# Head-norm squares in parts of 512, another order of a head's projections, and softmax bounds two steps later

## The edit

Four things. The squares of a head are no longer two operations over 2048 columns each, behind the last key eviction and behind the last query eviction; they are taken in parts of 512 columns (the key's rope part in two of 1024) right behind each eviction, and the norm matmuls wait for the count of parts. In a head's order of projections the rope queries go first by one group only (all four, for head 0, ahead of the key norm), the key norm comes before the nope queries; head 15 keeps its order. ScalarE takes the root of the bound three steps behind the query norm in place of one, and VectorE writes the bias four steps behind in place of two. The load of the rope keys is issued ahead of the fourth store of a head in place of after it, by the same condition on the scores.

```diff
@@ -159,9 +159,11 @@
     v = [("v", h, t) for t in range(4)]
     nk, nq = [("nk", h, 0)], [("nq", h, 0)]
     if h == 0:
-        order = kn + v[:2] + qn[:1] + nk + qn[1:] + qr + v[2:3] + nq + v[3:]
+        order = kn + v[:2] + qr + nk + qn + v[2:3] + nq + v[3:]
+    elif qr:
+        order = qr[:1] + kn + qr[1:] + nk + qn + v[:1] + nq + v[1:]
     else:
-        order = qr + kn + qn[:1] + nk + qn[1:] + v[:1] + nq + v[1:]
+        order = kn + qn[:1] + nk + qn[1:] + v[:1] + nq + v[1:]
     size = {"kn": (4, 216), "qn": (12, 216), "qr": (12, 216), "v": (16, 57), "nk": (8, 110),
             "nq": (8, 110)}
     return [(kind, at, t, *size[kind]) for kind, at, t in order]
@@ -326,10 +328,10 @@
             e.wait_ge(S["pj_pe"], 1)
             sync_load_kr(e, 1)
             for h in range(NH - 1):
-                if h >= 1:
-                    e.wait_ge(S["s_pe"], NS * h)
-                    sync_load_kr(e, h + 1)
                 for qg in range(4):
+                    if qg == 3 and h + 2 < NH:
+                        e.wait_ge(S["s_pe"], NS * (h + 1))
+                        sync_load_kr(e, h + 2)
                     sync_store_at(e, h, qg)
             e.wait_ge(S["pj_ev"], G_BASE[NH])
             for c in range(4):
@@ -632,7 +634,7 @@
                 elif kind == "qr":
                     e.wait_ge(S[f"wr{b}"], 16 * (whose // 2 + 1))
                 else:
-                    e.wait_ge(S["sq_rdy"], 2 * whose + (1 if kind == "nk" else 2))
+                    e.wait_ge(S["sq_rdy"], 14 * whose + (6 if kind == "nk" else 14))
             for k in range(first, end):
                 if kind == "kn":
                     m = e.matmul(PB(bank), B(A_W[b] + 128 * k, 128),
@@ -813,7 +815,7 @@
                     for num, kind, whose, part, _, end, size in FILL[h][n]:
                         if end == size:
                             dve_proj(e, num, kind, whose, part)
-                    if h + 1 < NH and n == min(NQ_STEP[h] + 2, NS - 1):
+                    if h + 1 < NH and n == min(NQ_STEP[h] + 4, NS - 1):
                         dve_bias(e, h + 1)
                     if st >= 1:
                         dve_gen(e, st - 1)
@@ -908,21 +910,26 @@
                     e.wait_ge(S["rq_rdy"], part + 1)
                 dst = B((A_QN if kind == "qn" else A_QR)[b] + 512 * part, 512)
                 e.tensor_tensor(dst, PB(bank), RSTQ(part), ALU.mult).then_inc(S["pj_ev"], 1)
-            for h in range(NH):
-                if num == place(h, "kn"):
-                    e.wait_ge(S[f"kr_in{h % 2}"], 16 * (h // 2 + 1))
-                    if h >= 1:
-                        e.wait_ge(S["pj_pe"], place(h - 1, "nq") + 1)
-                    dve_squares(e, A_KN[h % 2], A_KR[h % 2])
-                if num == max(place(h, "qn"), place(h, "qr") if h < NH - 1 else 0):
-                    e.wait_ge(S["pj_pe"], place(h, "nk") + 1)
-                    dve_squares(e, A_QN[h % 2], A_QR[(h // 2) % 2])
-
-        def dve_squares(e, nope, rope):
-            e.drain()
-            e.tensor_tensor(B(A_SQ, 2048), B(nope, 2048), B(nope, 2048), ALU.mult)
-            e.tensor_tensor(B(A_SQ + 2048, 2048), B(rope, 2048), B(rope, 2048),
-                            ALU.mult).then_inc(S["sq_rdy"], 1)
+            if kind == "kn":
+                h = whose
+                if part == 0 and h >= 1:
+                    e.wait_ge(S["pj_pe"], place(h - 1, "nq") + 1)
+                e.drain()
+                dve_square(e, 512 * part, A_KN[b] + 512 * part, 512)
+                if part == 2:
+                    e.wait_ge(S[f"kr_in{b}"], 16 * (h // 2 + 1))
+                if part >= 2:
+                    dve_square(e, 1024 * part, A_KR[b] + 1024 * (part - 2), 1024)
+            if kind == "qn":
+                if part == 0:
+                    e.wait_ge(S["pj_pe"], place(whose, "nk") + 1)
+                e.drain()
+                dve_square(e, 512 * part, A_QN[b] + 512 * part, 512)
+                dve_square(e, 2048 + 512 * part, A_QR[(whose // 2) % 2] + 512 * part, 512)
+
+        def dve_square(e, o, of, w):
+
+            e.tensor_tensor(B(A_SQ + o, w), B(of, w), B(of, w), ALU.mult).then_inc(S["sq_rdy"], 1)
 
         def dve_bound(e):
 
@@ -1061,7 +1068,7 @@
                     o, w = 128 * r, 512 - 128 * r
                     e.activation(B(A_P + 512 * (st % NP) + o, w), PB(st % 2, o, w), ACT.Exp,
                                  bias=F(F_NB + h % 2, 1), scale=SCALE).then_inc(S["exp_act"], 1)
-                    if h + 1 < NH and n == min(NQ_STEP[h] + 1, NS - 1):
+                    if h + 1 < NH and n == min(NQ_STEP[h] + 3, NS - 1):
                         act_bound(e, h + 1)
             for i in range(NTC + 2):
                 act_out_step(e, i)
```

## The computation

```python
q = rmsnorm(hidden_states @ q_a_w, q_a_ln_w) @ q_b_w
q = q.reshape(B, T, NUM_HEADS, HEAD_DIM)              # 128 "nope" + 64 "rope"
kv_raw = hidden_states @ kv_a_w
kv_latent = rmsnorm(kv_raw[..., :KV_LORA], kv_a_ln_w)
k_rope = kv_raw[..., KV_LORA:].reshape(B, T, NUM_KV_HEADS, QK_ROPE)
kv = (kv_latent @ kv_b_w).reshape(B, T, NUM_KV_HEADS, QK_NOPE + V_HEAD)
k_nope, v = kv[..., :QK_NOPE], kv[..., QK_NOPE:]
k = jnp.concatenate([k_nope, k_rope], axis=-1)
scores = jnp.einsum('bqhd,bkhd->bhqk', q, k) * scale
probs = jax.nn.softmax(jnp.where(causal, scores, min), axis=-1)
attn = jnp.einsum('bhqk,bkhd->bqhd', probs, v)
x = x + attn.reshape(B, T, NUM_HEADS * V_HEAD) @ o_w
x = x + ffn(layernorm(x))
```

## The kernel as it stood

| | before |
|---|---|
| median of 3 runs | 1613.12 us (1611.73 to 1613.23) |
| profiled execution, its own time | 1611.21 us |
| its span, slowest core | 1609.7 us (cores 1601.0 to 1609.7) |
| TensorE (PE) busy | 1473.0 us, 92% of the span |
| VectorE (DVE) busy | 685.7 us, 43% |
| ScalarE (ACT) busy | 557.7 us, 35% |
| mean granted TensorE clock | 0.985 to 0.988 |
| head 0's projections alone, 410 to 450 us | PE busy 31.77 of 40 us, granted clock 0.92 |

### Its profile

How to read it: one execution, slowest core, us unless ns; L and a number is a source line. 1 busy time by engine, 2 the same in 40 slices (tenths; PEclk the granted TensorE clock), 3 DMA queues, 4 the chain that set the end, 5 groups by cost and what they waited for, 6 DMA issues and landing times.

```text
span 1609.7 us, 28925 instructions; the slowest of 8 cores (1601.0 to 1609.7 us)
## 1 busy us (share of the span) xinstructions
PE 1473.0 (92%) x10057; PEld 789.1 (49%) x10057; DVE 685.7 (43%) x1281; ACT 557.7 (35%) x963; POOL 157.1 (10%) x345
## 2 busy tenths in 40 slices
PE   1979999999899999999999999999885999999997
PEld 1434444444355555555555555555552444444443
DVE  4353522334444344344344443443430555555554
ACT  2233311111145455545555555555562111111111
POOL 2000010000211110121111212101220000000000
PEclk9989999999999999999999999999997999999999
DMA  9932271000772111121201212011248244334212
GB/s 206 228 117 83 76 127 37 1 1 1 115 128 44 34 19 37 37 44 34 35 20 37 44 37 44 12 33 37 44 78 205 81 131 109 108 112 131 92 53 79
DMA packets 93066, 116.39 MB, mean 72 GB/s; under 512 B 70656, under 2 KB 74880, under 8 KB 86656
## 3 DMA queue, kind: packets, MB, share of 16 engines
q1 hardware_dynamic: 80880, 75.58, 16.1%
q0 software_dynamic: 12048, 38.94, 15.1%
HBM read 115.70 MB, written 29.36 MB: 90 GB/s over the span
## 4 chain that ended last, share of the span: by engine, by line
PE 83%; DMA 5%; DVE 5%; issue 2%; ACT 2%; DVEq 2%; SPq 0%; ACTq 0%
PE PS L518 19%; PE PS L649 15%; PE PS L597 14%; PE PS L670 6%; PE PS L692 6%; PE PS L672 6%; PE PS L579 4%; PE PS L616 4%; PE PS L638 3%; PE PS L643 2%; DMA attn_spill<-AB 2%; DMA AF<-kvln 2%; DVE AB L924 1%; DVE AB L923 1%; PE PS L654 1%
## 5 line engine op out<-in xcount | busy, mean ns | idle before, releaser
L1062 ACT ACTIVATE AB<-PS,AF 128x512 bf16<-128x512 f32 (+3 forms) x640 | 394.2, 623 | 313.7 <-PE PS L672 296.2
L518 PE MATMUL PS<-AB 128*128 128x512 bf16 x1536 | 335.4, 381 | 6.6 <-ACT AB L984 6.6
L649 PE MATMUL PS<-AB 128*128 128x512 bf16 x1152 | 312.1, 379 | 2.0 <-DVE AB L903 1.5
L597 PE MATMUL PS<-AB 128*128 128x512 bf16 x1024 | 235.4, 382 | 18.4 <-DMA AB<-attn_spill 18.4
L670 PE MATMUL PS<-AB 128*128 128x512 bf16 (+3 forms) x640 | 222.5, 348 | 26.0 <-ACT AB L1062 25.0
L518 PEld LDWEIGHTS PS<-AB 128*128 128x128 bf16 x1536 | 150.2, 98 | 187.6 <-issue 9.9
L692 PE MATMUL PS<-AB 128*128 128x129 bf16 x2176 | 229.5, 220 | 1.5 <-POOL AB L430 1.3
L692 PEld LDWEIGHTS PS<-AB 128*128 128x128 bf16 x2176 | 166.9, 98 | 128.3 <-issue 16.5
L672 PE MATMUL PS<-AB 128*128 128x512 bf16 (+3 forms) x640 | 222.4, 348 | 0.0
L910 DVE TENSOR_TENSOR AB<-PS,AB 128x512 bf16<-128x512 f32 x96 | 66.4, 691 | 249.8 <-PE PS L649 249.8
L430 POOL TENSOR_TENSOR AB<-AB 128x128 bf16<-128x128 bf16 x256 | 109.4, 433 | 634.2 <-ACT AB L1062 633.4
(11 more groups left out here) (100 smaller groups left out, 1089.4 us busy)
## 6 DMA issues: line engine op xcount, KB each, us to landing
AB<-x SPq DMA_DIRECT2D x32, 1024.0 KB, 8.1
out<-AB SPq DMA_DIRECT2D x15, 1024.0 KB, 5.0
AB<-wab POOLq DMA_DIRECT2D x24, 512.0 KB, 14.5
AB<-ow POOLq DMA_DIRECT2D x16, 512.0 KB, 22.9
attn_spill<-AB SPq DMA_DIRECT2D x64, 128.0 KB, 2.9
AB<-qbn POOLq DMA_DIRECT2D x16, 384.0 KB, 9.3
AB<-kvb POOLq DMA_DIRECT2D x16, 256.0 KB, 7.6
kr_spill<-AB SPq DMA_DIRECT2D x32, 128.0 KB, 2.0
```

Of the source, the lines that this page charges most:

```text
L518: m = e.matmul(PB(n % NBA), B(s + 128 * k, 128), B(HT(g, k), 512), start=(k == 0), stop=(k == 15), skip_group_check=True)
L597: m = e.matmul(PB(n % 3), B(P_AT[i % NA] + 128 * k, 128), B(ow_at(k) + 512 * g, 512), start=(k == 0), stop=(k == 15), skip_group_check=True)
L649: m = e.matmul(PB(bank), B(w + 128 * k, 128), QLAT(part, k), start=(k == 0), stop=(k == size - 1), skip_group_check=True)
L1062: e.activation(B(A_P + 512 * (st % NP) + o, w), PB(st % 2, o, w), ACT.Exp, bias=F(F_NB + h % 2, 1), scale=SCALE).then_inc(S["exp_act"], 1)
```

## A guess before measuring

TensorE was taken to bound the attention stage. Saving 39 of 41.1 us of waits, about 2 in head 0's wait and perhaps 1 from V eviction and clock gave 42: 1613 - 42 = 1571 us, range 1564 to 1583.

## On the chip

New time over old: 0.971, so faster.

The changed kernel takes 1566.38 us (median of 5 runs) against 1613.12 us: 46.7 us less, ratio 0.971 with a 95% interval of 0.9694 to 0.9725. In some executions of every kernel the cores of one die show a lower granted clock and the time is longer (1665.32 us is the changed kernel's longest), and all comparisons here leave those executions out.

A forecast was written before the change was run, and what follows sets the result against it.

The forecast's parts named there:

- TensorE as the bound, its waits as the prize: Attention stage, 450 to 1180 us: TensorE busy 687.16 of 730 us; two waits make up 41.1 of 42.8 idle, 39 saved.
- The late bound: Scores' wait for an exponential, 21.4 us in 14 pieces: two steps later, the bound's product meets ScalarE roughly as it arrives.
- The cut squares: Query norm's wait, 19.7 us in 16 pieces: two small squares, about 0.8 us for 2.4, covered by the V group.
- Head 0: Ahead of the stage: head 0's own wait of 2.6 us falls by about 2; V eviction and reduced clock may give 1.
- What was to remain: Of the 41.1 us of TensorE's two waits in the attention stage, 2 us were expected to stay.
- The rival: Key squares between evictions make TensorE wait for banks; 2.8 us in each of 15 heads ends at 1613; called unlikely, same 0.03.

## Review

### Why the prediction was right

The forecast was 1571 us, within 1564 to 1583; 1566.38 was measured. The saving was put at 42 us and was 46.7. The mechanism held; the misses are of size, and some of them cancel. Below, "stage" is the stretch from the first score matmul of head 0 to the last of head 15, and head 14 is the one during which head 15 is projected.

- **TensorE as the bound, its waits as the prize: right, and the main cause of the outcome.** The kernel does the same matmuls (busy 1473.0 and 1472.2 us), and the 16 heads' stage shrank from 767.7 to 724.9 us because two waits a head went: TensorE's wait for the squares of the query norm, and its wait for the exponential that ScalarE held back behind the root of the softmax bound. On core 1 they made up 17.8 and 23.1 us, 15 pieces each, and in the changed kernel none of the 30 is left.
- **The late bound: right in mechanism, too small in size.** ScalarE used to stand 3.58 us until VectorE's product came, with exponentials behind it. With the root two steps later, in one head of the changed kernel, two exponentials go first, the product is written at 583.53 us and the root starts at 583.63. The bound moved alone in the kernel before saved 24.9 us of the stage, and put back alone in the changed one it cost 25.15. The prediction had 21.4 us for it. Two things were missed. Head 15's bound wait (1.73 us at 1180.82 on core 6) lay just behind the window that was summed. And a wait in the trace is counted from the recorded end of the last matmul, which is later than when the next could have started: the four matmuls with V ahead of the wait are recorded as 0.39 us long, but in the unbroken stream of the changed kernel the next score matmul follows 0.22 to 0.26 us behind their start (583.22 after 582.96), so a recorded wait costs some 0.15 us more; per head the bound measured 1.63 us where 1.50 was recorded (moved alone, 49.23 to 47.60 us a head) and 1.67 where 1.55 was (put back, 46.51 to 48.18).
- **The cut squares: right.** Behind the last query eviction now stand two squares that take 0.76 us together (0.8 was estimated) in place of 2.4, and the V group covers them. 19.7 us were forecast for this wait. With the squares whole again and all else as in the changed kernel, 17.8 us of wait in 15 pieces came back and the stage was 19.9 us longer; a head took 1.26 us more, where the trace shows 1.19 as idle. That remainder is the overlap of the records again: ahead of this wait the last of TensorE's records runs 0.07 us (580.93 against 580.86) past the start of the next in an unbroken stream.
- **Head 0: right, the clock's share open.** 2 us for the norm's wait and 1 for the V eviction and the clock were forecast; head 0's projections lost 2.7 us. On core 1 the norm's wait fell from 2.6 to 1.0 us and the wait of 0.9 for the V eviction went. With the squares whole again and all else as in the changed kernel both came back, and with them the 2.7 us. The clock's part is small or none: from 410 to 450 us the granted clock lay between 0.91 and 0.96 by core in both kernels, and on core 1, with 0.96 in both, the stretch lost 2.65 us all the same. On the slowest core of before the first score matmul took a recorded 0.63 us in place of 0.38; what that gave there was not measured apart.
- **What was to remain: wrong.** 2 us of the two waits were expected to stay; none did. The 1.8 us that the window from 450 to 1180 us shows in the changed kernel are six short waits of head 15, which the kernel before has as well, behind that window. That they come to about 2 us is chance.
- **The rival, that the key squares between the evictions keep the PSUM banks full and TensorE waiting: didn't come.** The key groups waited 0.3 us in all for evictions in the stage (0.6 before). Even with the load of the rope keys put back behind the fourth store, where VectorE stood 6.26 us in head 14 on core 1, it was the norm that waited, 3.25 us, and the key groups' wait stayed at 0.3.
- **Left out of the sum: the order and the load.** The new order of projections was given no price. With the old order in heads 1 to 14 the stage is 2.1 us shorter on all eight cores (1564.95 us in time, not to be told from 1566.38), so this part of the change costs a little. The earlier load is worth 2.5 us of stage as the median of the cores once the squares are in parts, up to 5.9 on a core, by one execution.

The parts side by side, each by the length of the 16 heads' stage (median of the cores; 767.7 us before, 724.9 changed):

| what was run | stage | against |
|---|---|---|
| before, bound later alone | 742.8 | 24.9 less than before |
| changed, bound put back | 750.05 | 25.15 more than changed |
| changed, squares whole again | 744.8 | 19.9 more |
| changed, old order in heads 1 to 14 | 722.8 | 2.1 less |
| changed, load of the rope keys put back | 727.4 | 2.5 more |

The put-backs add to 25.15 + 19.9 + 2.5 - 2.1 = 45.5 us of stage, 2.7 more than the 42.8 by which the two kernels differ. The excess lies in head 14: there, on core 1, the put-backs cost 1.66 (bound), 1.61 (squares) and 3.32 (load), 6.6 us in all, where the kernels differ by 3.5. With whole squares the late load costs less: on core 1 of the kernel before VectorE waits 2.05 us for the keys in that head, and no wait of TensorE for squares is longer than 1.2.

The Trainium skill's page "TensorE: Matmul & The Clock Gate", in its Part 2, "What happens when you issue a matmul", says that the drain of one matmul overlaps the fill of the next, so that in a stream the distance between starts goes by the columns alone, 215.7 ns for 512 at full clock. The trace agrees: in the changed kernel the two matmuls of a score start at 582.30 and 582.52 us, 0.22 us apart, while each is recorded as 0.38 us long.

### What to carry to other kernels

Where one engine is the bound, list its waits a repetition and sum them over all repetitions; each recovered wait on that engine is worth its idle time and the overlap of the records besides (here 1.63 us for a recorded 1.50, and 1.67 for 1.55). A small chain through other engines should be placed as many steps behind its producer as its latency needs, so that nothing in an in-order engine stands behind it; and an operation whose result is needed soon should be cut so that only the last part stands behind the last input. Cutting moves a need for data ahead: what the early parts read, such as the rope keys here, must be loaded earlier too, or the in-order engine holds up evictions that used to go first.

### What the hardware showed

- Four parts cost VectorE more than the whole. The 2048-column bf16 square follows the one before after 1.14 us (685.16 to 686.30 in the kernel before), two parts of 512 take 0.76 us where one alone takes 0.42 or 0.43, so a part adds 0.34 and four would take 1.36, an estimate from these rows. VectorE's busy time rose by 18.4 us over the whole kernel, and no wait of TensorE came of it. The Trainium skill's page "VectorE: DVE Perf Modes", in its section on the TRN2 errata, says that operations from SBUF pay a fixed extra time per instruction, whatever their size; the 0.22 us for three more instructions agrees with that in kind.
- The same transfer of 256 KB of rope keys took 5.3 us from issue to landing on core 1 when issued at 1098.44 us, ahead of two 512 KB weight loads, and 9.4 when issued at 1102.96, behind them, in two kernels whose heads started within 0.5 us of each other. Over the 13 heads before, it took 4.4 to 5.8 us ahead of the weight loads, 6.2 to 7.3 behind two of them (640 KB) and 9.2 to 9.6 behind three (1 MB).
